# Rests between units of weight sums, a levelled attention plan and rows ahead of weights in a sandwich transformer layer

**Trace summary.** One profiled execution on the slowest core, in us unless ns is written; L12 is line 12 of the kernel. 1 busy time (PEld: TensorE's weight loads), 2 busy tenths in 40 slices (PEclk: granted clock), 3 DMA queues, 4 the chain that ended last, 5 costly groups with the idle time before them and its releaser, 6 DMA issues.

```text
span 5123.4 us, 101659 instructions; the slowest of 8 cores (5096.9 to 5123.4 us)
## 1 busy us (share of the span) xinstructions
PE 4807.4 (94%) x37852; PEld 3463.3 (68%) x38018; DVE 2286.0 (45%) x5355; ACT 1329.6 (26%) x3289; POOL 355.8 (7%) x643
## 2 busy tenths in 40 slices
PE   3989989999888988899999999999999999999997
PEld 2545548888444555578888885588846886488853
DVE  4235543232444444443323445664365544664433
ACT  2455442111787766641110000100010000100001
POOL 0011001111000000001110000000000000000000
PEclk8999999999999999999999999999999999999998
DMA  7455446777654444468965557685577756766565
GB/s 182 78 126 111 94 100 138 163 153 161 148 127 114 111 100 102 101 149 175 186 133 157 151 152 245 215 258 169 165 263 220 241 152 212 244 220 209 152 197 161
DMA packets 408833, 837.51 MB, mean 163 GB/s; under 512 B 36643, under 2 KB 130980, under 8 KB 387108
## 3 DMA queue, kind: packets, MB, share of 16 engines
q1 hardware_dynamic: 316340, 570.40, 37.2%
q0 software_dynamic: 92016, 260.61, 25.1%
HBM read 797.31 MB, written 171.97 MB: 189 GB/s over the span
## 4 chain that ended last, share of the span: by engine, by line
PE 82%; DMA 7%; DVE 5%; issue 2%; DVEq 2%; ACT 1%; another core or an unknown queue 0%; SPq 0%; ACTq 0%; POOL 0%; POOLq 0%
PE pb L954 30%; PE pb L900 17%; PE pb L991 14%; PE pb L856 13%; DMA w<-big 5%; PE pb L775 4%; PE pb L814 3%; DVE tmp L1202 1%; ACT tmp L1482 1%; DMA ring<-w 1%; PE pb L828 1%; DMA big<-x 1%; DVEq L1200 1%; DVE bnx L1068 1%; DVE big L1054 0%
## 5 line engine op out<-in xcount | busy, mean ns | idle before, releaser
L954 PE MATMUL pb<-big,ring 128*128 128x256 bf16 x14336 | 1569.8, 273 | 13.5 <-DVE big L1108 5.9
L954 PEld LDWEIGHTS pb<-big,ring 128*128 128x128 fp8e4 x14336 | 1402.0, 98 | 181.8 <-issue 19.0
L1482 ACT ACTIVATE tmp<-pb,eb_sb 128x64 bf16<-128x64 f32 (+4 forms) x2720 | 985.0, 518 | 585.9 <-DVE pb L1188 281.2
L856 PE MATMUL pb<-big,ring 128*128 128x512 bf16 x3904 | 1056.7, 385 | 18.3 <-DVE big L1365 8.8
L900 PE MATMUL pb<-ring,big 128*128 128x256 bf16 x8192 | 909.2, 273 | 2.2 <-DVE big L1211 1.4
L900 PEld LDWEIGHTS pb<-ring,big 128*128 128x128 bf16 x8192 | 798.9, 98 | 96.0 <-issue 2.2
L991 PE MATMUL pb<-ring,big 128*128 128x512 fp8e4 x3584 | 783.3, 379 | 6.7 <-DMA ring<-w 4.9
L775 PEld LDWEIGHTS pb<-Vb,tmp 128*128 128x128 bf16 x4352 | 345.7, 99 | 449.1 <-issue 208.6
L991 PEld LDWEIGHTS pb<-ring,big 128*128 128x128 bf16 x3584 | 347.9, 98 | 419.8 <-issue 11.2
L775 PE MATMUL pb<-Vb,tmp 128*128 128x129 bf16 x4352 | 476.0, 222 | 145.5 <-DVE tmp L1202 88.1
L856 PEld LDWEIGHTS pb<-big,ring 128*128 128x128 bf16 x3904 | 382.5, 99 | 304.4 <-issue 20.6
(11 more groups left out here) (102 smaller groups left out, 2597.4 us busy)
## 6 DMA issues: line engine op xcount, KB each, us to landing
ring<-w SPq DMA_DIRECT2D x1344, 256.0 KB, 2.8
w<-big SPq DMA_DIRECT2D x96, 896.0 KB, 5.6
ring<-wo POOLq DMA_DIRECT2D x256, 256.0 KB, 5.6
ring<-wq POOLq DMA_DIRECT2D x248, 256.0 KB, 4.6
big<-k SPq DMA_DIRECT2D x96, 512.0 KB, 7.0
xf<-x SPq DMA_DIRECT2D x30, 1024.0 KB, 12.2
xf<-x1sp POOLq DMA_DIRECT2D x26, 1024.0 KB, 9.9
xf<-x POOLq DMA_DIRECT2D x24, 1024.0 KB, 9.0
```

The source lines that it names most:

```text
L856: m = t.matmul(pb[b][:, :].rearrange("p (t n) -> p t n", t=4), w, xn_moving(i, c), start=(c == 0), stop=(c == 31))
L954: m = t.matmul(half2(bk), piece8(n)[:, c * 128:(c + 1) * 128], op_moving(src, SLOT_OF[k], c), start=(c == 0 and k in (0, 1, 2, 6)), stop=( ...
L1482: m = s.activation(PT[:, g % NPT, off:off + w], pb[SB[g % 3]][:, off:off + w], AF.Exp, bias=eb[:, col:col + 1], scale=SCALE)
```

**Old kernel.**

| | before |
|---|---|
| time, median of 3 runs | 5135.86 us |
| the profiled execution, its own time | 5125.98 us |
| its span, slowest core | 5123.4 us |
| TensorE (PE) busy, share of the span | 4807.4 us, 94% |
| VectorE (DVE) busy | 2286.0 us, 45% |
| ScalarE (ACT) busy | 1329.6 us, 26% |
| granted TensorE clock, mean of core 0 | 0.985 |
| PE in the chain that ended last | 82% |
| DMA in that chain | 7% |

**Computes.**

```python
def attn(hidden_states, Wqkv, Wo):          # 32 query heads, one shared K and V head, d = 128
    qkv = hidden_states @ Wqkv              # [8, 2048, 4096] @ [4096, 34 * 128]
    scores = jnp.einsum('bqhd,bkd->bhqk', q, k) * scale
    scores = jnp.where(causal, scores + slopes[:, None, None] * (pos_k - pos_q), NEG_INF)
    probs = jax.nn.softmax(scores, axis=-1)
    return jnp.einsum('bhqk,bkd->bqhd', probs, v).reshape(B, S, H) @ Wo

def ffn(x, k0, s0, k1, s1, k2, s2):         # boolean weights: +1 or -1, all 4096 x 4096
    h = jax.nn.relu(s0 * conn_dense(k0, x)) * 2.0
    h = jax.nn.relu(ei_dense(h, k1, s1, 0.8)) * 2.0
    return ei_dense(h, k2, s2, 0.8)

x = x + _layernorm(attn(_layernorm(x), Wqkv, Wo))
x = x + _layernorm(ffn(_layernorm(x), k0, s0, k1, s1, k2, s2))
```

**Modification.**

- Each unit of weight sums is followed by four turns in which VectorE does no part of it (`REST`); the turns are spread over the stage by the same rule, ten for a unit instead of six.
- `plan_steps` places the steps of attention by a rate of ScalarE time per TensorE time, instead of ScalarE time per slot. In the first stage the first steps may stand from unit 6 on, not 12.
- VectorE scales two query tiles of a head with one `tensor_tensor` of 256 columns, instead of two `tensor_scalar` of 128.
- GpSimd's queue loads the kept weight tiles 0, 1 and 2 only once x row tiles 1, 2 and 3 have landed. The seventh row tile goes to the ring's space, which is empty then, and the ring's loads begin after it has been normalised. Every row tile has its own semaphore.
- The banks of the value products have names of their own: `PVB` and `pv_bank`; the score banks `SB` are (2, 3, 7) in both kernels.

```diff
-PV0 = 4
+PVB = (4, 5)
...
-ROW_AT = (None, 128 * KIB, QO, 48 * KIB, None, 128 * KIB, None, 128 * KIB)
+ROW_AT = (None, 128 * KIB, QO, 48 * KIB, None, 128 * KIB, None, None)
...
+REST = 4
...
+def pv_bank(hh, z):
+
+    return PVB[(2 * hh + z) % 2]
...
     last = 68 * NE_U + W_POS
-    cost = [sum(0.15 + w / 930 for _, w, _ in _subtiles(h, i, kt)[2])
-            for i, h, kt in steps]
-    left = sum(cost)
+    end = last - TAIL - 2
+    act, pe = [], []
+    for i, h, kt in steps:
+        _, wd, subs = _subtiles(h, i, kt)
+        act.append(sum(0.15 + w / 930 for _, w, _ in subs))
+        pe.append(wd / 2400 + min(4, 4 * i + 4 - kt) * 0.0565)
+    left, spare = sum(act), sum(pe)
     out = {}
-    begin = 2 * KEEP * NE_U if P == 0 else 5 * NE_U
+    begin = KEEP * NE_U if P == 0 else 5 * NE_U
+    spare += (end - begin) * 0.43
     budget = 0.0
     j = 0
     for at in range(begin, last):
-        budget += left / (last - TAIL - 2 - at) if at < last - TAIL - 2 else 1e9
+        rate = left / spare if at < end else 1e9
+        budget += rate * 0.43
+        spare = max(spare - 0.43, 1e-3)
         while j < n:
             i, h, _ = steps[j]
             if at < (UNIT_OF[i, h + 2] + 1) * NE_U + 3:
-                budget = min(budget, 1.0)
+                budget = min(budget, 0.7)
                 break
-            if budget < cost[j] / 2:
+            if budget < act[j] / 2:
                 break
             out.setdefault(at, []).append(j)
-            budget -= cost[j]
-            left -= cost[j]
+            budget += rate * pe[j] - act[j] if at < end else 0
+            left -= act[j]
+            spare = max(spare - pe[j], 1e-3)
             j += 1
-    where = last - TAIL
-    tail = max(where, max(out))
+    tail = max(last - TAIL, max(out))
...
+        if use == (0, 1, 2):
+            return ring[:, 0:2 * D].bitcast(F32)
...
-                e.wait_ge(sZN, zrow(0, 1, 2) + 1)
+                e.wait_ge(sZN, 8)
...
                 for p in range(KEEP):
+                    if p < 3:
+                        gp.wait_ge(sRow[p + 1], 32)
                     gp.dma_start(out=kept(p), in_=wq_h[QKV_ORDER[p]]
                                  ).then_inc(sKept[p], 16)
-                gp.wait_ge(sHeld, 4)
+                gp.wait_ge(sZN, 7)
                 for stage in ORDER[:4]:
                     ring_load(stage)
...
                 for n in range(8):
                     i, tl = n // 4, n % 4
-                    if n >= 4:
-                        sy.wait_ge(sZN, (1, 2, 5, 6)[n - 4])
+                    if n in (4, 5, 7):
+                        sy.wait_ge(sZN, {4: 1, 5: 2, 7: 5}[n])
                     for hf in range(2):
                         sy.dma_start(
                             out=row((0, i, tl))[:, hf * 2048:(hf + 1) * 2048],
                             in_=x_h[n * 128:n * 128 + 128,
                                     hf * 2048:(hf + 1) * 2048]
-                            ).then_inc(sRow[(0, 1, 2, 3, 0, 1, 0, 1)[n]], 16)
+                            ).then_inc(sRow[n], 16)
...
                     for u in range(N_UNITS):
                         yield from unit_sums(u)
+                        for _ in range(REST):
+                            yield
...
-                            v.reciprocal(rec[:, 2 * z:2 * z + 2],
-                                         pb[PV0 + z][:, 128::256])
+                            ps = pb[pv_bank(hh, z)][:, :].rearrange(
+                                "p (x n) -> p x n", x=2)
+                            v.reciprocal(rec[:, z, :], ps[:, :, 128])
                             v.drain()
-                            for x in range(2):
-                                m = v.tensor_scalar(
-                                    AN[:, hh % 2, 2 * z + x, :],
-                                    pb[PV0 + z][:, 256 * x:256 * x + 128],
-                                    rec[:, 2 * z + x:2 * z + x + 1], None, ALU.mult)
+                            m = v.tensor_tensor(
+                                AN[:, hh % 2, 2 * z:2 * z + 2, :], ps[:, :, 0:128],
+                                rec[:, z, :].rearrange("p (x n) -> p x n", n=1
+                                                       ).broadcast_to([128, 2, 128]),
+                                ALU.mult)
                             m.then_inc(sATe, 1)
...
-                    whole = 6 * UNITS_IN["qkv", P]
+                    whole = (6 + REST) * UNITS_IN["qkv", P]
```

More of the change, by code:

```diff
@@ L332, in build_program @@
     cst = sbt("cst", [128, 2], F32)
-    rec = sbt("rec", [128, 4], F32)
+    rec = sbt("rec", [128, 2, 2], F32)
     bnx = sbt("bnx", [128, 2, 8, 6], F32)
@@ L390, in build_program @@
     sXL = [[sem("sXLS0"), sem("sXLS1")], [sem("sXLP0"), sem("sXLP1")]]
-    sRow = [sem(f"sRow{n}") for n in range(4)]
+    sRow = [sem(f"sRow{n}") for n in range(8)]
     sX1 = sem("sX1")
@@ L771, in pv @@
                     for qt in range(q0, 4):
-                        b = PV0 + qt // 2
+                        b = pv_bank(hh, qt // 2)
                         if kt == 0 and qt % 2 == 0:
@@ L783, in pv @@
                     if kt == 4 * i + 1:
-                        free[PV0] = (sATe, 2 * hh + 1)
+                        free[pv_bank(hh, 0)] = (sATe, 2 * hh + 1)
                     if kt == 4 * i + 3:
-                        free[PV0 + 1] = (sATe, 2 * hh + 2)
+                        free[pv_bank(hh, 1)] = (sATe, 2 * hh + 2)
                 def back(i, h):
@@ L1093, in landed_row @@
                         n = 4 * i + tl
-                        vw.wait_ge(sRow[(0, 1, 2, 3, 0, 1, 0, 1)[n]],
-                                   32 * (1, 1, 1, 1, 2, 2, 3, 3)[n])
+                        vw.wait_ge(sRow[n], 32)
                     else:
@@ L1393, in slices @@
                             att_side(P, j)
-                    whole = 6 * UNITS_IN["wo", P]
+                    whole = (6 + REST) * UNITS_IN["wo", P]
                     done = 0
```

**Outcome.** Run time went down by 3.1%.

The kernel after takes 4978 us (4977.56 and 4978.59), against 5134.7 to 5140.0 us before: the ratio is 0.9691, 95% interval 0.9663 to 0.9719, so 3.1% faster. The medians over all runs (5050.16 and 5137.94 us) contain runs in which the cores of one die had a lower clock and took longer; such runs are left out of the ratio and of all times that follow, and where a profile is of one, a core of the other die is read.

A forecast was written before the change was run, and what follows sets the result against it. The prediction took TensorE to bound the two projection stages that carry attention. Waits 60, clock 10, first projection 20 and start 5 summed to 95 us off 5135.9, so 5041 us, range 4995 to 5105.

The forecast's parts named there:

- the start (5 us): Start: rows loaded first bring the fourth row some 15 us sooner, but later loads must still land; 5 us kept.
- the first projection (20): First projection: idle stretches of the same kind, 19 us in 500 to 700; some 20 us won in all.
- the clock (10): Second projection, with the clock at 0.94 in the early stretch: 10 us won by clock.
- the levelled plan: Attention in the projections: the new plan spreads ScalarE's early load over TensorE's time; no separate size in the sum.
- TensorE's 99 us of waits ahead of the value matmuls: Second projection: TensorE idles 53.5 us for VectorE's scaling and 45.7 us for ScalarE's exponentials; 60 of 99 us won.
- Nearly all of VectorE's waits for the store go: Second projection: VectorE stands 189.7 us for the store; four empty turns give it some 9 us, so nearly all should go.
- ScalarE's early load (170.67 of 200 us): Second projection: ScalarE carries 170.67 of 200 us early and 137.51 late, which the new plan spreads over TensorE's time.
- Banks worth nothing: Value products of attention: banks stay 4 and 5, as before, worth nothing.
- one scaling for two worth nothing on the path: Attention's scalings: one per pair saves VectorE some ten us, off the path.

**Why the prediction was right in its direction and too small.**

The forecast was 5041 us, with a range of 4995 to 5105; the kernel takes 4978 us. The direction and the main cause were right. What failed is the sum: the terms for the start (5 us), for the first projection (20) and for the clock (10) were each too small, and the levelled plan, which was to help, was worth nothing.

The main cause of the 3.1% is the four empty turns behind each unit of weight sums. VectorE makes the sums in one buffer, and the first operation of the next unit waits until the store of the last has landed. VectorE's work goes in order, so the causal masks and the scalings of attention, which stand behind that operation, come late; exponentials wait for masks, and TensorE for exponentials and scalings. With the rests undone alone the kernel took 5108 us instead of 4978. With the same four turns moved into the middle of each unit, so that the gap before the next unit is short again, it took 5197 (one run). With the rests as the only change the kernel before went from 5106 to 5010 us.

- *TensorE's 99 us of waits ahead of the value matmuls come from VectorE standing before the store, and 60 of them can be won.* Right, in cause and size. Over the whole second projection these waits went from 97.8 to 33.3 us, 64.5 less. With the rests undone they were 97.1 again. The stage is 981.1 us long, not 960: the rows that the prediction read (1310 to 2270 us) leave out its first 55 us and take in 34 us of the output projection, which changed these waits little (99.2 against 97.8). The Trainium skill says in "PSUM — Partial Sum Buffer", section "Engine vs sequencer instructions", that the queues of ScalarE, VectorE and GpSimd are strictly first in, first out; by that rule masks can't pass a waiting sum, and the trace agrees: ScalarE's wait for masks fell from 83.2 to 42.5 us as VectorE's wait for the store fell from 215.7 to 91.4.
- *Nearly all of VectorE's waits for the store go, as four rests give it 9 us.* Too much: in the second projection 91.4 of 215.7 us are left, in 25 waits of up to 10.8 us, though a store lands in 5.7 us in the median. A rest is a turn in VectorE's program, not a time: where no step of attention holds VectorE back, it can run through its rests ahead of TensorE. That this is why the 25 waits stay was not tried.
- *10 us of clock.* This is a mis-sized term. In the second projection the granted clock rose from 0.97 to 0.99, about 20 us as an estimate. With the rests undone it was 0.96 there, with the rests in the middle of the unit 0.95. Two kernels with the old plan, with and without rests, show it in the matmuls themselves: the same 6583 matmuls of this stage kept TensorE busy 847.66 and 874.41 us, 26.8 us apart. The clock has two levels, 1.2 and 2.4 GHz. Its mean was 0.94 from 1300 to 1500 us before, where TensorE worked 166.49 us of 200, and 1.00 in the output projection, where it worked 466.68 us of 469.50. So each wait taken away is paid back with a second gain, and the prediction priced at most half of it. The Trainium skill says in "TensorE: Matmul & The Clock Gate", section "What's actually happening", that the throttled state is the default and activity releases it. By that rule, too, the trace agrees: the clock was lower, at 0.95, in the kernel whose TensorE waited most.
- *ScalarE's early load (170.67 of 200 us) costs TensorE time, and the levelled plan helps.* This step was wrong. With the old plan put back, ScalarE was busy 191.27 of 200 us, TensorE worked 189.78 of them at clock 1.00, and the kernel took 4980.6 us against 4978. Early in the stage, 45 to 245 us behind its start, ScalarE was busy 186.93 us with the old plan and 161.53 with the levelled one, and TensorE worked 181.47 and 183.04 us, both at 0.97. So the load of ScalarE was not what held TensorE there. Without rests, with the old plan, it worked 173.29 us in that place, at 0.95: the rests explain a part, and some 17 us of idle time stay with either plan.
- *20 us in the first projection.* Mis-sized, judged from one 200 us window (in which 19 matmul records are missing, so that its idle time is overstated). The stage is 33.5 us shorter, and 45.9 longer than that with the rests undone. The rests are worth the 45.9 us; some 12 us of them are hidden, as the sooner start is partly given back in this stage: with the old order of loads it took 643.6 us instead of 656.1.
- *5 us at the start, since six weight tiles and four more rows must still land.* Mis-sized: the fourth row came 26.6 us sooner and not 15, the first unit began 26 us sooner, and putting the old order back cost 17 us. The loads behind take back a third to a half, not two thirds; the start moved 238 GB/s instead of 202, which a count of what must land leaves out.
- *Banks worth nothing, one scaling for two worth nothing on the path.* The banks are the same, (4, 5) by the same parity, and nothing in the windows asks for more. The new scaling takes 425 ns for a pair instead of twice 347, and the scalings together 108.8 us of VectorE's time instead of 156.2, 47 less where some ten were forecast. Whether that is off the path was not tested by itself. Without rests, with the old plan, the second projection took 984.6 us against 981.1 on the slowest cores, but over the eight cores the stretch around it was 14 us shorter in the median (1897.8 against 1911.9 us). With rests no difference shows there (1838.1 with one scaling and the levelled plan, 1836.2 with two and the old plan, the start as before in both).

In sum the forecast was 95 us and the spans show 147.5: the start missed by 21 us by its first unit (12 by its end effect), the first projection by 13.5, the second by 16.7. The times are 158 us apart, as the traced run of the kernel before was 10 us shorter than its median.

**What to carry to other kernels.**

When an engine that works in order serves two masters, ask how far each of its operations that waits for a DMA stands from the operation that starts this DMA. With one buffer, the same work in the same number of turns took 130 us less than without rests, or 89 us more, by where the empty turns stood (5108, 4978 and 5197 us). An operation that may wait long costs not its own wait but what is queued behind it. And a high busy share (here ScalarE's 96%) is no bound by itself; look for who waits for it.

**What the runs showed of the hardware.**

Idle stretches on TensorE cost more than their length here. With the rests moved inside, the output projection between the two stages took 468.2 us as ever, but in the second projection busy PE rose from 844.38 to 883.63 us for 6551 matmuls (6552 after), at clock 0.95 instead of 0.99: 39 us of the 129 by which the stage was longer are slower matmuls, not waits. The pair with the old plan shows the same, 874.41 us at 0.96 without rests and 847.66 at 0.99 with them, for 6583 matmuls each.

Order among the loads also moved the rate: with the rows first the 69.5 us before the first unit moved 238 GB/s at a DMA share of 0.89, with both streams at once the 95.7 us before it moved 202 GB/s at 0.84. Over the same first 95.7 us it is 238 GB/s at 0.92 against 202.
